# The first cross layer of a recommendation tower: one float32 product per block in place of three rounded passes

## The diff under test

The pairs stay in float32, in three slots, and go straight from VectorE to TensorE; the weights are the sum of the pair and its twin, in float32. ScalarE's rounding and VectorE's subtraction of the pairs and of these weights are gone, and so are their slots. One float32 product takes the place of the three passes. The second layer and the result of the first (`cur0_hi`, `cur0_lo`) are as before.

```diff
-ACT_PAIRS_HI = [2, 6, 9, 15, 16, 24, 26]
-DVE_PAIRS_LO = [4, 6, 12, 15, 16, 25, 30]
...
             def layer0(q, j, first):
-                pe.wait_ge(s_pairs_lo, BLOCKS * q + j + 1)
+                pe.wait_ge(s_pairs, BLOCKS * q + j + 1)
                 if j == 0 and not first:
                     pe.wait_ge(s_cur0_lo, 2 * q)
-                hi, lo = pairs_hi[:, j % SLOTS, :], pairs_lo[:, j % SLOTS, :]
-                pe.matmul(cur0_ps[:, :], w0_hi[:, j, :], hi, start=(j == 0), stop=False)
-                pe.matmul(cur0_ps[:, :], w0_lo[:, j, :], hi, start=False, stop=False)
-                pe.matmul(cur0_ps[:, :], w0_hi[:, j, :], lo, start=False,
+                pe.matmul(cur0_ps[:, :], w0[:, j, :], pairs[:, j % SLOTS, :], start=(j == 0),
                           stop=(j == BLOCKS - 1)).then_inc(s_cur0, 1)
...
-            def pairs_hi_part(q, j, first):
-                act.wait_ge(s_pairs, BLOCKS * q + j + 1)
-                if not (first and j < SLOTS):
-                    act.wait_ge(s_cur0, BLOCKS * q + max(j - SLOTS + 1, 0))
-                act.activation(pairs_hi[:, j % SLOTS, :], pairs[:, j % PAIR_SLOTS, :], ACT.Copy).then_inc(s_pairs_hi, 1)
...
-                if not (first and j < PAIR_SLOTS):
-                    dve.wait_ge(s_pairs_lo, BLOCKS * q + max(j - PAIR_SLOTS + 1, 0))
-                dve.tensor_tensor(pairs[:, j % PAIR_SLOTS, :], x_shift[:, j, :], x_rep[:, :],
+                if not (first and j < SLOTS):
+                    dve.wait_ge(s_cur0, BLOCKS * q + max(j - SLOTS + 1, 0))
+                dve.tensor_tensor(pairs[:, j % SLOTS, :], x_shift[:, j, :], x_rep[:, :],
                                   ALU.mult).then_inc(s_pairs, 1)
-
-            def pairs_lo_part(q, j):
-                dve.wait_ge(s_pairs_hi, BLOCKS * q + j + 1)
-                dve.tensor_tensor(pairs_lo[:, j % SLOTS, :], pairs[:, j % PAIR_SLOTS, :],
-                                  pairs_hi[:, j % SLOTS, :].bitcast(F32), ALU.subtract).then_inc(s_pairs_lo, 1)
...
-            dve.tensor_tensor(pair_stage, pair_stage, twin_stage, ALU.add).then_inc(s_w0, 1)
-            dve.wait_ge(s_w0_hi, 1)
-            dve.tensor_tensor(w0_lo[:, :, :], pair_stage, w0_hi[:, :, :].bitcast(F32), ALU.subtract).then_inc(s_w0_lo, 1)
+            dve.tensor_tensor(w0[:, :, :], pair_stage, twin_stage, ALU.add).then_inc(s_w0, 1)
```

More of the change, by code:

```diff
@@ L79 @@
 LO = 3 * P
-PAIR_SLOTS = 2
 SLOTS = 3
@@ L129, in build @@
         w2_sb = sb("w2_sb", [P, NF * M])
-        w0_hi = sb("w0_hi", [P, BLOCKS, M], F32R)
-        w0_lo = sb("w0_lo", [P, BLOCKS, M], F32R)
+        w0 = sb("w0", [P, BLOCKS, M])
         ident = sb("ident", [P, P])
@@ L146, in build @@
         x_shift = sb("x_shift", [P, BLOCKS, COLS])
-        pairs = sb("pairs", [P, PAIR_SLOTS, COLS])
-        pairs_hi = sb("pairs_hi", [P, SLOTS, COLS], F32R)
-        pairs_lo = sb("pairs_lo", [P, SLOTS, COLS], F32R)
+        pairs = sb("pairs", [P, SLOTS, COLS])
         cur0_hi = sb("cur0_hi", [P, COLS], F32R)
@@ L219, in build @@
         s_w0 = sem("s_w0")
-        s_w0_hi = sem("s_w0_hi")
-        s_w0_lo = sem("s_w0_lo")
         s_w1_hi = sem("s_w1_hi")
@@ L224, in build @@
         s_pairs = sem("s_pairs")
-        s_pairs_hi = sem("s_pairs_hi")
-        s_pairs_lo = sem("s_pairs_lo")
         s_cur0 = sem("s_cur0")
@@ L533, in _ @@
             mm.then_inc(s_dT_ps, 1)
-            pe.wait_ge(s_w0_lo, 1)
+            pe.wait_ge(s_w0, 1)
             for j in range(BLOCKS):
@@ L646, in quad @@
                     if not last:
-                        if pos in ACT_PAIRS_HI:
-                            pairs_hi_part(q + 1, ACT_PAIRS_HI.index(pos), False)
                         if pos == ACT_CUR0_LO:
@@ L702, in _ @@
                           allow_slow_non_contiguous=True).then_inc(s_rest_in, 16)
-            act.wait_ge(s_w0, 1)
-            act.activation(w0_hi[:, :, :], pair_stage, ACT.Copy).then_inc(s_w0_hi, 1)
             act.wait_ge(s_f1_in, 16)
@@ L713, in _ @@
             act.activation(w_dense[0:DENSE_ROWS, :], dense_w_stage, ACT.Copy).then_inc(s_dense_hi, 1)
-            for j in range(BLOCKS):
-                pairs_hi_part(0, j, True)
             cur0_hi_part(0, False)
@@ L835, in quad @@
                             make_pairs(q + 1, DVE_PAIRS.index(pos), False)
-                        if pos in DVE_PAIRS_LO:
-                            pairs_lo_part(q + 1, DVE_PAIRS_LO.index(pos))
                         if pos == DVE_CUR0_LO:
@@ L872, in _ @@
                 make_pairs(0, j, True)
-                if j:
-                    pairs_lo_part(0, j - 1)
-            pairs_lo_part(0, BLOCKS - 1)
             cur0_lo_part(0, False)
```

## The computation

```python
e = jnp.stack([tbl_0[ids[:, 0]], ..., tbl_38[ids[:, 38]]], axis=1)   # (1024, 39, 16)
x0 = xk = e
for W in [f0, f1, f2]:
    z = jnp.einsum('bfd,bgd->bfgd', x0, xk).reshape(b, f * g, d)
    cur = jnp.einsum('bpd,pm->bmd', z, W)        # m = 128
    outs.append(cur)
    xk = cur
z = jnp.sum(jnp.concatenate(outs, axis=1), axis=-1)
h = jnp.concatenate([z, dense_ctx], axis=1)
h = jnp.maximum(h @ W_top1 + b_top1, 0.0)
h = jnp.maximum(h @ W_top2 + b_top2, 0.0)
y = h @ W_top3
```

## The kernel as it stood

| what | value |
|---|---|
| time, median of three runs | 1551.23 us (1549.73 to 1551.61) |
| span of the profiled execution | 1543.1 us |
| VectorE (DVE) busy | 1372.0 us, 89% |
| TensorE (PE) busy | 1309.8 us, 85% |
| GpSimd (POOL) busy | 1075.7 us, 70% |
| ScalarE (ACT) busy | 1021.0 us, 66% |
| DVE, product of the pairs, L763, x224 | 217.4 us, 971 ns each |
| ACT, high part of the pairs, L615, x224 | 148.1 us, 661 ns each |
| POOL, adds L396, x512 | 715.2 us, 1397 ns each |
| PE, one float32 record of 128x512, L564 | 592 ns |

### One profiled run, no edit

How to read it: one execution, slowest core, us unless ns; L and a number is a source line. 1 busy time by engine, 2 the same in 40 slices (tenths; PEclk the granted TensorE clock), 3 DMA queues, 4 the chain that set the end, 5 groups by cost and what they waited for, 6 DMA issues and landing times.

```text
span 1543.1 us, 28079 instructions
## 1 busy us (share of the span) xinstructions
PE 1309.8 (85%) x5496; PEld 990.4 (64%) x5496; DVE 1372.0 (89%) x3243; ACT 1021.0 (66%) x3398; POOL 1075.7 (70%) x837
## 2 busy tenths in 40 slices
PE   0078888899888889989898898889898988989989
PEld 0056666677666667667676676667676666667765
DVE  3179999999999999999999989899999999999950
ACT  2047777767766777767676766767676767777761
POOL 7487777976777768976788767877678765454540
PEclk9989999999999999999999999999999999999999
DMA  7341242223221242222312242121422241212010
GB/s 180 70 84 32 55 78 55 57 57 57 53 57 31 56 76 56 57 46 40 71 43 54 54 78 57 38 49 33 76 55 58 56 68 39 54 30 54 3 35 1
DMA packets 155734, 85.00 MB, mean 55 GB/s; under 512 B 112578, under 2 KB 122050, under 8 KB 155572
## 3 DMA queue, kind: packets, MB, share of 16 engines
q1 hardware_dynamic: 134084, 73.27, 23.0%
q10 hardware_dynamic: 11504, 7.71, 1.9%
q0 software_dynamic: 9984, 2.58, 1.6%
HBM read 77.00 MB, written 6.49 MB: 54 GB/s over the span
## 4 chain that ended last, share of the span: by engine, by line
DVE 41%; issue 23%; PE 23%; POOL 6%; DVEq 3%; ACT 2%; DMA 1%; ACTq 0%; SPq 0%; POOLq 0%
DVE acc L798 13%; DVE pairs L763 6%; DVE pairs_lo L769 6%; PE y_ps L498 5%; PE y_ps L500 4%; PE y_ps L499 4%; POOL gathered_x L380 4%; DVE fold L812 4%; DVE cur L822 2%; DVE fold L817 2%; DVE fold L815 2%; DVE acc L794 2%; ACT scaled L633 2%; PE gram_ps L475 2%; DVEq L797 2%
## 5 line engine op out<-in xcount | busy, mean ns | idle before, releaser
L396 POOL TENSOR_TENSOR scaled<-scaled 128x512 f32<-128x512 f32 x512 | 715.2, 1397 | 313.1 <-ACT scaled L633 289.8
L633 ACT ACTIVATE scaled<-y_ps,x_sb 128x128 f32<-128x128 f32 x2944 | 809.8, 397 | 155.4 <-DVE cur L822 148.8
L498 PE MATMUL y_ps<-w_hi,cur_hi 128*128 128x512 f32 (+1 forms) x1280 | 577.2, 451 | 127.4 <-DVE acc L798 115.4
L798 DVE SCALAR_TENSOR_TENSOR acc<-y_ps,x_sb,acc 128x128 f32<-128x128 f32 x1792 | 504.9, 339 | 6.3 <-PE y_ps L500 6.2
L500 PE MATMUL y_ps<-w_hi,cur_lo 128*128 128x512 f32 (+1 forms) x1280 | 505.2, 395 | 0.0
L499 PE MATMUL y_ps<-w_lo,cur_hi 128*128 128x512 f32 (+1 forms) x1280 | 504.2, 394 | 0.0
L380 POOL DMA_INDIRECT gathered_x<-in_tbl,ids_sb x312 | 348.8, 1118 | 101.4 <-issue 72.7
L498 PEld LDWEIGHTS y_ps<-w_hi,cur_hi 128*128 128x128 f32 x1280 | 246.0, 192 | 248.3 <-DVE acc L798 164.2
L615 ACT ACTIVATE pairs_hi<-pairs 128x512 fp32r<-128x512 f32 x224 | 148.1, 661 | 245.3 <-DVE pairs L763 245.3
L500 PEld LDWEIGHTS y_ps<-w_hi,cur_lo 128*128 128x128 f32 x1280 | 245.8, 192 | 53.0
L499 PEld LDWEIGHTS y_ps<-w_lo,cur_hi 128*128 128x128 f32 x1280 | 247.5, 193 | 43.3 <-issue 1.4
(11 more groups left out here) (61 smaller groups left out, 705.1 us busy)
## 6 DMA issues: line engine op xcount, KB each, us to landing
x_shift<-x_by_feature SPq DMA_DIRECT2D x96, 312.0 KB
x_shift<-x_by_feature SPq DMA_DIRECT2D x96, 234.0 KB
x_rep<-x_by_feature SPq DMA_DIRECT2D x96, 78.0 KB
gathered_x<-in_tbl,ids_sb POOLq DMA_INDIRECT x312, 6.0
x_diag<-x_by_column SPq DMA_DIRECT2D x256, 10.0 KB
x_by_column<-permuted_x SPq DMA_DIRECT2D x8, 320.0 KB, 3.0
x_sb<-x_by_column SPq DMA_DIRECT2D x32, 80.0 KB
x_by_feature<-gathered_x SPq DMA_DIRECT2D x7, 312.0 KB, 5.4
```

Of the source, the lines that this page charges most:

```text
L396: pool.tensor_tensor(scaled[:, par, 0, :], scaled[:, par, 0, :], scaled[:, par, k, :], ALU.add).then_inc(s_added, 1)
L498: pe.matmul(y, cur0_hi[:, xs], w1_hi[:, ws], start=True, stop=False)
L633: act.activation(scaled[:, c % 2, ACT_GROUPS.index(j), k * M:(k + 1) * M], y_ps[:, pos % Y_BANKS, k * M:(k + 1) * M], ACT.Copy, scale=x_sb ...
L798: dve.scalar_tensor_tensor(out=a, in0=y, scalar=x, in1=a, op0=ALU.mult, op1=ALU.add).then_inc(s_acc, 1)
```

## Measured

New time over old: 0.924, so faster.

The changed kernel takes 1433.39 us (median of four, 1429.0 to 1435.61), beside 1550.86 us for the kernel before on the same chip: a ratio of 0.924, with a 95% interval of 0.922 to 0.926, or 117 us less.

The account below looks back on a forecast made before the run. VectorE bounds the kernel before, TensorE becomes tighter after: at most 165 us of the loop can go, less 45 us of waiting leaves 120, plus about 6 us at the start; forecast 1425 us, range 1390 to 1470 us.

Parts of the forecast that it names:

- VectorE was the bound, and its subtraction was on the path: Middle of the run: VectorE busy 1276 of 1325 us; the low-part subtraction taken off it lies all on the path.
- the 148 us of rounding on ScalarE: Rounding of the pairs: the change takes 148 us off ScalarE, which is not the bound.
- The size of what VectorE gives up: Low-part subtraction on VectorE: 224 x 908 ns = 203 us, leaving VectorE's demand at about 1,170 us.
- TensorE's cost of a block: First layer on TensorE: one float32 product of 512 columns costs about 0.86 us, 0.17 more than three passes.
- the 38 us that this adds: First layer on TensorE: the longer float32 products add 224 x 0.17 = 38 us.
- TensorE would become the tighter engine: After the change VectorE's demand is about 1,170 us and TensorE's about 1,210, so TensorE is tighter.
- The loop was taken as 1,375 us: Length of the loop in the kernel before, put at about 1,375 us.
- TensorE's demand: TensorE's work by the spacing of its starts: some 1,170 us before the change, about 1,210 after.
- 165: Loop: at most 165 us can go, with TensorE as the tighter engine at about 1,210 us.
- the 45 us allowed for waiting: Loop: VectorE and TensorE still wait for each other, losing 45 us of the 165.
- The forecast gain of 120 us in the loop: Loop: 120 us gained, what is left of 165 us after 45 us lost to waiting.
- The 6 us at the start: First blocks: each pair is multiplied without two further steps, giving about 6 us more.

## Looking back

### Why the prediction was right

It forecast 1425 us, 1390 to 1470; the kernel took 1433.39.

**VectorE was the bound, and its subtraction was on the path: shown.** This is the main cause. The loop over the quads went from 1405.3 to 1295.7 us because VectorE, busy for 96% of the middle stretch, no longer subtracts the low parts of 224 blocks. With 224 such subtractions put back into the changed kernel, for no reader at all, it took 1548.97 us, beside 1544.80 us for the kernel before, run again with it; with the subtraction alone taken out of the kernel before it took 1411.13 us. Dropping ScalarE's rounding alone gave 1540.45 us, a ratio of 0.997 to the same 1544.80: the 148 us of rounding on ScalarE were beside the path, as forecast.

**The size of what VectorE gives up was put too high.** The forecast counted 224 x 908 ns = 203 us. VectorE's busy time fell from 1372.0 to 1221.0 us, by 151. About 24 us went back into the neighbours: the pair products and the five folds took 656.5 us together before (217.4 + 65.6 + 123.9 + 76.1 + 120.4 + 53.1) and take 680.8 after (198.9 + 78.8 + 103.6 + 108.1 + 130.7 + 60.7). The rest, 28 us, is how the rows count: an instruction starts up to 0.1 us before the one ahead of it ends, so the busy times of two groups share time that their sum counts twice. The lengths of all VectorE records add up to 1618.8 us before and 1439.8 after, 179 us less, where the busy time fell by 151. Nor were the 203 us all work: of the 224 subtractions the 141 that start while no GpSimd add runs have a median of 0.68 us, and 224 x 0.68 = 152 us. The 51 us above that are largely waiting beside GpSimd (shown below for a neighbour), and such waiting can pass to the next instruction. No run separates the two: the subtraction put back or taken out brings its waiting along.

**TensorE's cost of a block was right.** A float32 product of 512 columns was to cost 0.86 us for 0.69, worked out from one of 320 columns; the trace shows 0.86, the median of 207 blocks that follow without a wait. Of the 38 us that this adds, 11 to 18 reach the end: the changed kernel with three passes of 0.69 us in place of its product took 1416.47 us. So the change as made is a gain of VectorE's time against a smaller loss on TensorE.

**That TensorE would become the tighter engine was right in part.** The chain that ended last went from 23% to 63% TensorE. But with 38 us less on TensorE not 38 us came off, and VectorE rose to 95% in the middle stretch: the two engines are nearly level, and neither alone sets the time.

**Two steps of the sum were off and made up for each other.** The loop was taken as 1,375 us and was 1405. TensorE's demand was put at about 1,210 us; by its spacings it is about 1,178 (217 blocks x 0.86 = 187, second layer 863, 126 Gram products x 0.54 = 68, 273 products of the third layer x 0.22 = 60; the first quad's 7 blocks lie before the loop). So up to 227 us could have gone, not 165. Against that far more than the 45 us allowed for waiting stays on top of this demand: 1296 - 1178 = 118 us of the loop. Before it was 1405 - 1141 = 264 us, as the blocks then took 217 x 0.69 = 150. The loops, before and after (start:end, length; busy time of TensorE, its weight loads, VectorE, ScalarE and GpSimd; granted clock of TensorE, DMA share, GB/s):

```profile
84.81:1490.06 1405.25, 1250.30 (x5290) 957.95 (x5291) 1342.20 (x3209) 995.40 (x3360) 1022.13 (x785) 0.97 0.26 53
85.05:1380.74 1295.69, 1225.40 (x5072) 913.75 (x5073) 1196.79 (x2992) 896.39 (x3143) 974.04 (x786) 0.98 0.28 57
```

TensorE has no record in 155 us of the loop before and in 70 us after. A second part of the 118 us is not waiting but TensorE's clock: in 44 us of the changed loop (11 stretches) it was granted 0.50, the level of 1.2 GHz, and there a pass follows after 0.43 us instead of 0.23. That costs some 20 us, estimated as half of the 39 us in which TensorE was busy there. Before it was 75 us (19 stretches), and 82 us with the subtraction put back. So some of the gain is TensorE's clock, which the sum left out; in nine of the 11 stretches it fell behind a wait of about 2 us for VectorE, as here. The timeline of TensorE in the changed kernel, and the stretch that began at 291.58 us:

```profile
290.07 0.50 PE L485 MATMUL y_ps<-w_hi,cur_hi 128*128 128x512 f32 x1 [2.29 <-DVE acc L766]
...
291.68 0.63 PE L486 MATMUL y_ps<-w_lo,cur_hi 128*128 128x512 f32 x1
292.11 0.63 PE L487 MATMUL y_ps<-w_hi,cur_lo 128*128 128x512 f32 x1
...
291.58:294.99 3.41, 2.98 (x9) 2.12 (x8) 3.41 (x8) 2.82 (x9) 2.75 (x3) 0.50 0.00 0
```

The forecast gain of 120 us in the loop and the measured 110 are close because the two errors, 62 and 73 us, have opposite signs: that part was luck.

**The 6 us at the start did not come.** In the kernel before VectorE's first pair came at 72.95 us and the loop began at 84.81; in the changed one at 74.31 (the data landed 1.4 us later) and 85.05. From the first pair on 1.1 us were gained, not 6: VectorE now waits for TensorE there, 3.0 us in four waits, since TensorE is slow at that point. The changed kernel's timeline of TensorE (start us, us, line), seven float32 blocks in 14 records, and the second and third record by themselves:

```profile
75.15 8.63 PE L452 MATMUL cur_ps<-pairs,w 128*128 128x512 f32 x14 [53.62 <-DVE pairs L737]
76.13 1.06 PE L452 MATMUL cur_ps<-pairs,w 128*128 128x512 f32 x1
76.99 1.06 PE L452 MATMUL cur_ps<-pairs,w 128*128 128x512 f32 x1
```

They take 8.63 us, 1.23 us a block on average, not the 0.86 of the loop. Up to the one at 79.55 us the records start about 0.86 us apart, from 80.18 us on 0.43: the first blocks run at half the pace of the loop and the last ones at its pace.

**Why TensorE still waits: in part argued.** Of its idle time in the changed kernel, 65 us are waits before a group of the second layer for VectorE to free a bank. That VectorE is late because its work comes in pieces of uneven length fits the trace, and no run tried it. Timeline of VectorE in the changed kernel, and the three GpSimd lines about it (start us, us, line):

```profile
805.11 0.29 DVE L785 TENSOR_TENSOR fold<-fold 128x128 f32<-128x128 f32 x1
...
815.74 1.27 DVE L785 TENSOR_TENSOR fold<-fold 128x128 f32<-128x128 f32 x1
816.94 0.68 DVE L747 TENSOR_REDUCE cross0T<-cur_ps 128x512 f32 x1
```

```profile
802.96 1.83 POOL L386 TENSOR_TENSOR scaled<-scaled 128x512 f32<-128x512 f32 x1 [0.20 <-ACT scaled L613]
805.97 1.30 POOL L386 TENSOR_TENSOR scaled<-scaled 128x512 f32<-128x512 f32 x1 [1.19 <-ACT scaled L613]
...
815.45 1.42 POOL L386 TENSOR_TENSOR scaled<-scaled 128x512 f32<-128x512 f32 x1 [0.24 <-ACT scaled L613]
```

The same fold of 128 columns takes 0.29 us while GpSimd is between adds (its add ended at 804.79, the next began at 805.97), and 1.27 us when it starts 0.29 us into one: the add ended at 816.87, the fold at 817.01. The Trainium skill, page "SBUF — State Buffer", section "Who interferes with whom", says that a VectorE instruction with two inputs in SBUF contends with a GpSimd instruction that reads SBUF, and that the port they share is an exclusive lock; these lines agree. They are no single case: of the 128 such folds 87 start while a GpSimd add runs, and every one of these ends 0.15 us after that add, at 1.28 us on average; the other 41 have a median of 0.29 us. Taken over the pair products and the five folds, the records are together some 300 us longer than if each took what the quickest tenth of its kind takes (0.28 to 0.68 us). By this estimate about a quarter of VectorE's 1221 us of busy time is waiting, before as after. How much of the remaining 118 us this makes was not tried.

### What to carry to other kernels

When one engine is busy for 96% of a long stretch and the others for 70 to 90%, work taken off it can be worth more than half of its length, even if another engine needs longer for it: here 203 us of rows on VectorE bought 109 to 117 us, at 38 us more on TensorE. Read an engine's demand from the spacing of its starts, take the next bound from that, and then allow for more waiting between two nearly level engines than seems fair: 118 us of a 1296 us loop remained here. Here a row's busy time was more than what went with it, as its neighbours lengthened and rows overlap; and a busy engine may be one that waits behind another's access, so compare an instruction's mean with its time in a quiet stretch.

### What the runs showed of the hardware that was not expected

A float32 product costs close to four rounded passes: 0.86 us for 512 columns, where a pass takes 0.23. The Trainium skill, page "FP8 and Floating Point Precision", section "TensorE Precision Notes", speaks of four passes for true float32; 0.86 / 0.23 = 3.7 comes near to that, and the 0.22 us for 128 columns fit the same price a column.

After 53.8 us without work, TensorE's first passes in the kernel before came 0.43 us apart, against 0.23 us in the loop. The profile prints a granted clock of 1.00 for that start, but this is no reading: the trace's clock records begin at 78.90 us (at 79.95 us in the changed kernel), and a stretch without a record is printed as 1.00. Where there are records, 0.43 us between passes goes with a granted clock of 0.50, as in the stretch from 291.58 us above. The timeline of TensorE in the kernel before:

```profile
75.74 0.63 PE L464 MATMUL cur_ps<-pairs_hi,w_lo 128*128 128x512 f32 x1
76.17 0.63 PE L465 MATMUL cur_ps<-pairs_lo,w_hi 128*128 128x512 f32 x1
76.60 0.63 PE L463 MATMUL cur_ps<-pairs_hi,w_hi 128*128 128x512 f32 x1
```

VectorE's 128x512 subtraction, put back with no reader, cost 986 ns on average in the middle of the other work, though such an instruction took 0.69 us at the start of the kernel before, where no GpSimd add ran. Of the 224 the 88 that start during a GpSimd add took 1.35 us on average; the other 136 have a median of 0.68 us.
